# Pairwise interactions: bf16 split products scaled by v v^T, against float32 Gram matrices of x*v

## The edit

Each batch's block is now made as a Gram matrix in float32. The matrix v is repeated and turned once, so that each 32-row quarter of the array holds v^T in 16 of its rows (vT). For a group of four batches, one float32 product with a one-hot matrix (pick) spreads the four rows of x, one to a quarter; VectorE multiplies that by vT into the sides, and eight float32 products of 16 rows (four quarters, two halves t) write the four finished blocks into four PSUM banks. ScalarE copies batches 0 and 2 to the store buffer and VectorE batches 1 and 3. Eight banks are used in turn, five to a group. The bf16 splits, the copy of the sides on ScalarE and the scaling by vv go. The linear term is one product on 128 partitions, with a second load of x (512 KB, four rows to a partition), and is stored from SyncE's queue after group 12. The first two groups are stored in smaller pieces (four of 256 KB, two of 512 KB), the others in 1 MB, again with 2 KB to a partition and batch.

```diff
+    TILE = 32
+    GROUP = P // TILE
+    GROUPS = B // GROUP
+    CHUNK = 32
+    CHUNKS = B // CHUNK
+    PER_CHUNK = CHUNK // GROUP
+    ROWS = B // P
+    LOOP = 8
+    LOOPS = GROUPS // LOOP
+    STEPS = GROUP + 1
+    BANKS = 8
+    EACH = GROUP // 2
...
-        x_sb = sb("x_sb", [PARTS * ROUND, ROUNDS * F])
-        parts = sb("parts", [PARTS * ROUND, ROUNDS * F], bf16)
-        vv = sb("vv", [P, H * F])
-        sides = sb("sides", [P, UNITS, 2, 2, F], bf16)
...
+        x_sb = sb("x_sb", [CHUNK, CHUNKS * F])
+        x_rows = sb("x_rows", [P, ROWS, F])
+        w_rows = sb("w_rows", [P, F])
+        linear = sb("linear", [P, ROWS, F])
         ident = sb("ident", [P, P])
-        pick_left = sb("pick_left", [PARTS * ROUND, ROUND, QUAD], bf16)
-        pick_right = sb("pick_right", [PARTS * ROUND, ROUND, QUAD], bf16)
+        pick = sb("pick", [CHUNK, PER_CHUNK, P])
         v_sb = sb("v_sb", [P, H, K])
-        vT = sb("vT", [K, F])
-        inter = sb("inter", [P, STEPS, STEP, H * F])
+        v_wide = sb("v_wide", [P, H, GROUP, TILE])
+        vT = sb("vT", [P, F])
+        sides = [sb(f"sides{n}", [P, F]) for n in range(2)]
+        inter = sb("inter", [P, LOOP, GROUP, H * F])
+        bank = [ctx.enter_context(nc.psum_tensor(f"bank{n}", [P, H, F], fp32)) for n in range(BANKS)]
+        def bank_at(i, pos):
+            return bank[(STEPS * i + pos) % BANKS]
...
+            def store(n, e0, e1, done):
+                rows = inter_out[n * GROUP + e0:n * GROUP + e1, :]
+                sp.dma_start(rows.rearrange("b (p f) -> p b f", p=P),
+                             inter[:, n % LOOP, e0:e1, :]).then_inc(done, DMA)
...
+            for n in range(2, GROUPS):
+                sp.wait_ge(act_moved, (n + 1) * EACH)
+                sp.wait_ge(dve_moved, (n + 1) * EACH)
+                store(n, 0, GROUP, stored[n % LOOP])
+                if n == LINEAR_AT:
+                    sp.wait_ge(linear_made, 1)
+                    sp.dma_start(linear_out.rearrange("(p c) f -> p c f", c=ROWS), linear[:, :, :]).then_inc(linear_stored, DMA)
...
-            def multiply(u, s, g, t):
-
-                rows = sides[g * QUAD:g * QUAD + TERMS, u, s, :, :]
-                return pe.matmul(pair_slot(u, 2 * s + g // 2)[:, g % 2, t * F:(t + 1) * F],
-                                 rows[:, 0, t::H], rows[:, 1, :], start=True, stop=True)
...
+            def spread_x(n, c, to):
+                pe.matmul(to, pick[:, n % PER_CHUNK, :], x_sb[:, c], start=True, stop=True).then_inc(spread, 1)
+            def spread_next(r, i):
+                c = r + (i + 1) // PER_CHUNK
+                spread_x(i + 1, bass.ds(c * F, F), bank_at(i, 0)[:, 0, :])
+            def make_group(r, i, first, last):
+                n = r * LOOP + i
+                more = not (last and i == LOOP - 1)
+                if more:
+                    if first and i == 1:
+                        pe.wait_ge(pick_ready, 2)
+                    if first and i == PER_CHUNK - 1:
+                        pe.wait_ge(x_loaded, DMA)
+                    spread_next(r, i)
+                pe.wait_ge(sides_ready, n + 1)
+                for t in range(H):
+                    for e in range(GROUP):
+                        if t == 0:
+                            if e == 0 and not (first and i < 2):
+                                pe.wait_ge(act_moved, (n - 1) * EACH)
+                            if e == 1 and not (first and i < 2):
+                                pe.wait_ge(dve_moved, (n - 1) * EACH)
+                            if e == 3 and not (first and i < 1):
+                                pe.wait_ge(act_moved, n * EACH - 1)
+                        elif e == GROUP - 1 and more and not (first and i < 1):
+                            pe.wait_ge(dve_moved, n * EACH - 1)
+                        rows = slice(e * TILE, e * TILE + K)
+                        mm = pe.matmul(bank_at(i, 1 + e)[:, t, :], sides[i % 2][rows, t::H], sides[i % 2][rows, :],
+                                       start=True, stop=True)
+                        if t == H - 1:
+                            mm.then_inc(made, 1)
+            pe.wait_ge(v_repeated, 1)
...
-                act.activation(sides[:, u, :, :, :].rearrange("p s a f -> p s (a f)"),
-                               sides_slot((u - 1) % UNITS)[:, :, :], ACT.Copy).then_inc(sides_ready, 1)
+            def move_group(r, i, first):
+                n = r * LOOP + i
                 if not first:
+                    act.wait_ge(stored[i], r * DMA)
+                    if i == 0:
+                        act.wait_ge(early_stored, 4 * DMA)
+                for e in (0, 2):
+                    act.wait_ge(made, n * GROUP + (e + 1))
+                    act.activation(inter[:, i, e, :], bank_at(i, 1 + e)[:, :, :].rearrange("p t f -> p (t f)"),
+                                   ACT.Copy).then_inc(act_moved, 1)
...
-                        dve.tensor_tensor(inter[:, s, 2 * k:2 * k + 2, :],
-                                          pair_slot(s // 2, 2 * (s % 2) + k)[:, :, :], vv_twice,
-                                          ALU.mult).then_inc(pair_scaled, 1)
+            dve.memset(v_wide[:, :, :, :], 0.0).then_inc(v_zeroed, 1)
+            dve.memset(pick[:, :, :], 0.0).then_inc(pick_zeroed, 1)
+            dve.wait_ge(v_zeroed, 1)
+            dve.wait_ge(v_loaded, DMA)
+            dve.tensor_copy(v_wide[:, :, :, 0:K], v_sb[:, :, :].rearrange("p h (a k) -> p h a k", a=1)
+                            .to_broadcast([P, H, GROUP, K])).then_inc(v_repeated, 1)
+            dve.wait_ge(turned, 1)
+            dve.tensor_copy(vT[:, :], TURNED[:, 0, :]).then_inc(vT_ready, 1)
+            dve.wait_ge(vT_ready, 1)
+            dve.wait_ge(spread, 1)
+            dve.tensor_tensor(sides[0][:, :], bank_at(-1, 0)[:, 0, :], vT[:, :], ALU.mult).then_inc(sides_ready, 1)
+            def next_sides(r, i, first):
+                n = r * LOOP + i
+                dve.wait_ge(spread, n + 2)
+                if not (first and i == 0):
+                    dve.wait_ge(made, n * GROUP)
+                dve.tensor_tensor(sides[(i + 1) % 2][:, :], bank_at(i, 0)[:, 0, :], vT[:, :], ALU.mult).then_inc(sides_ready, 1)
+            def move_group(r, i, first, last):
+                n = r * LOOP + i
+                if not (last and i == LOOP - 1):
+                    next_sides(r, i, first)
+                if not first:
+                    dve.wait_ge(stored[i], r * DMA)
+                    if i == 0:
+                        dve.wait_ge(early_stored, 4 * DMA)
+                for e in (1, 3):
+                    dve.wait_ge(made, n * GROUP + (e + 1))
+                    dve.tensor_copy(inter[:, i, e, :],
+                                    bank_at(i, 1 + e)[:, :, :].rearrange("p t f -> p (t f)")).then_inc(dve_moved, 1)
...
...
```

More of the change, by code:

```diff
@@ L87, in pairwise_interactions @@
         x_first_loaded = sem("x_first_loaded")
-        x_rest_loaded = sem("x_rest_loaded")
+        x_loaded = sem("x_loaded")
+        x_rows_loaded = sem("x_rows_loaded")
         ident_zeroed = sem("ident_zeroed")
-        picks_zeroed = sem("picks_zeroed")
         ident_ready = sem("ident_ready")
-        picks_ready = sem("picks_ready")
-        vT_turned = sem("vT_turned")
+        pick_zeroed = sem("pick_zeroed")
+        pick_ready = sem("pick_ready")
+        turned = sem("turned")
         vT_ready = sem("vT_ready")
[L95 to L103, removed]
+        spread = sem("spread")
         sides_ready = sem("sides_ready")
-        pair_made = sem("pair_made")
-        pair_scaled = sem("pair_scaled")
-        step_stored = [sem(f"step_stored{s}") for s in range(STEPS)]
+        made = sem("made")
+        act_moved = sem("act_moved")
+        dve_moved = sem("dve_moved")
+        stored = [sem(f"stored{j}") for j in range(LOOP)]
         early_stored = sem("early_stored")
@@ L120, in _ @@
             sp.dma_start(v_sb[:, :, :], v.rearrange("(h p) k -> p h k", p=P)).then_inc(v_loaded, DMA)
[L121 to L145, removed]
@@ new lines, in _ @@
+            sp.wait_ge(act_moved, 1)
+            store(0, 0, 1, early_stored)
+            sp.wait_ge(dve_moved, 1)
+            store(0, 1, 2, early_stored)
+            sp.wait_ge(act_moved, 2)
+            store(0, 2, 3, early_stored)
+            sp.wait_ge(dve_moved, 2)
+            store(0, 3, 4, stored[0])
+            sp.wait_ge(act_moved, 3)
+            sp.wait_ge(dve_moved, 3)
+            store(1, 0, 2, early_stored)
+            sp.wait_ge(act_moved, 4)
+            sp.wait_ge(dve_moved, 4)
@@ new lines, in _ @@
+            store(1, 2, 4, stored[1])
+            for n in range(2, GROUPS):
[5 more added lines that the diff above has]
+                    sp.dma_start(linear_out.rearrange("(p c) f -> p c f", c=ROWS), linear[:, :, :]).then_inc(linear_stored, DMA)
+            sp.wait_ge(linear_stored, DMA)
@@ L150, in _ @@
+            sp.wait_ge(early_stored, 4 * DMA)
+            for i in range(LOOP):
```

(151 more changed lines are left out.)

43 lines of the change are left out of this document (7 added, 36 removed).

## What the kernel has to compute

```python
linear = w * x
vv = v @ v.T
inter = jnp.einsum('bi,bj,ij->bij', x, x, vv)
return jnp.concatenate([linear, inter.reshape(B, -1)], axis=1)
```

## Where the time went without the edit

| what | before |
|---|---|
| time, median of 3 runs (lowest to highest) | 346.78 us (346.74 to 347.24) |
| span of the profiled execution | 345.2 us |
| VectorE busy | 301.9 us (87%) |
| TensorE busy | 147.8 us (43%) |
| ScalarE busy | 67.5 us (20%) |
| GpSimd busy | 42.5 us (12%) |
| moved by DMA, HBM written | 136.41 MB, 134.74 MB |
| chain that ended last | SyncE's queue 59%, VectorE 18%, DMA 8% |

### Its profile

One profiled execution on the slowest core, in us unless ns is written; L12 is line 12 of the kernel. 1 busy time (PEld: TensorE's weight loads), 2 busy tenths in 40 slices (PEclk: granted clock), 3 DMA queues, 4 the chain that ended last, 5 costly groups with the idle time before them and its releaser, 6 DMA issues.

```text
span 345.2 us, 4371 instructions
## 1 busy us (share of the span) xinstructions
PE 147.8 (43%) x1286; PEld 47.1 (14%) x1286; DVE 301.9 (87%) x264; ACT 67.5 (20%) x67; POOL 42.5 (12%) x40
## 2 busy tenths in 40 slices
PE   4645554454444444444444444444444444443100
PEld 2211111111111111111111111111111111111000
DVE  4999999999999999998998998998998998998800
ACT  3321122222221221221221221221221221221000
POOL 5699980000000000000000000000000000000000
DMA  7999999999999999999999999999999999999997
GB/s 154 328 408 405 408 407 357 408 408 408 409 408 408 408 409 409 408 408 409 408 408 408 408 410 408 408 408 409 408 408 408 409 408 408 408 408 407 408 408 274
DMA packets 69747, 136.41 MB, mean 395 GB/s; under 512 B 2512, under 2 KB 4080, under 8 KB 69744
## 3 DMA queue, kind: packets, MB, share of 16 engines
q1 hardware_dynamic: 69456, 135.75, 102.4%
q0 software_dynamic: 144, 0.52, 0.6%
q10 hardware_dynamic: 144, 0.10, 0.1%
HBM read 1.62 MB, written 134.74 MB: 395 GB/s over the span
## 4 chain that ended last, share of the span: by engine, by line
SPq 59%; DVE 18%; DMA 8%; issue 7%; DVEq 1%; PE 1%; ACT 0%
SPq L137 57%; DVE inter L338 18%; DMA out_dram<-inter 8%; SPq L136 1%; DMA v_sb<-in_L_rec_v_dram 1%; DVEq L52 1%; SPq L143 0%; DVEq L335 0%; DVE parts L316 0%; DVE parts L321 0%; PE slot L211 0%; PE slot L247 0%; ACT sides L289 0%; PE slot L199 0%; DVEq L337 0%
## 5 line engine op out<-in xcount | busy, mean ns | idle before, releaser
L338 DVE TENSOR_TENSOR inter<-slot,vv 128x1024 f32<-128x1024 f32 x256 | 297.9, 1219 | 22.1 <-DMA out_dram<-inter 19.9
L211 PE MATMUL slot<-sides 9*128 9x256 bf16 x1024 | 79.2, 402 | 125.9 <-DVE inter L338 125.0
L297 ACT ACTIVATE sides<-slot 128x1024 bf16<-128x1024 f32 x63 | 64.5, 1024 | 241.9 <-PE slot L199 241.9
L199 PE MATMUL slot<-parts,pick_left 96*128 (+1 forms) x128 | 52.1, 407 | 45.2 <-DVE inter L338 44.5
L199 PE MATMUL slot<-parts,pick_right 96*128 (+1 forms) x128 | 53.9, 421 | 0.0
L211 PEld LDWEIGHTS slot<-sides 9*128 9x128 bf16 x1024 | 18.2, 105 | 187.0 <-DVE inter L338 110.8
L199 PEld LDWEIGHTS slot<-parts,pick_left 96*128 96x128 bf16 x128 | 16.3, 127 | 79.6 <-DVE inter L338 38.2
L199 PEld LDWEIGHTS slot<-parts,pick_right 96*128 96x128 bf16 x128 | 17.0, 133 | 4.0
L184 POOL TENSOR_TENSOR linear<-x_sb,w_sb 32x768 f32<-32x768 f32 x5 | 9.0, 1798 | 0.0
L175 POOL TENSOR_TENSOR rest<-x_sb,parts 64x768 f32<-64x768 f32 x5 | 8.2, 1636 | 0.4
L180 POOL TENSOR_TENSOR rest<-rest,parts 32x768 f32<-32x768 f32 x5 | 8.2, 1632 | 0.4
(11 more groups left out here) (17 smaller groups left out, 7.3 us busy)
## 6 DMA issues: line engine op xcount, KB each, us to landing
out_dram<-inter SPq DMA_DIRECT2D x124, 1024.0 KB, 13.4
out_dram<-inter SPq DMA_DIRECT2D x8, 512.0 KB, 3.4
x_sb<-in_r_x_dram SPq DMA_DIRECT2D x3, 480.0 KB, 7.0
out_dram<-linear POOLq DMA_DIRECT2D x1, 512.0 KB, 10.3
x_sb<-in_r_x_dram ACTq DMA_DIRECT2D x2, 32.0 KB, 2.0
x_sb<-in_r_x_dram SPq DMA_DIRECT2D x1, 32.0 KB, 2.3
w_sb<-in_L_rec_w_dram ACTq DMA_DIRECT2D x1, 32.0 KB, 3.3
v_sb<-in_L_rec_v_dram SPq DMA_DIRECT2D x1, 16.0 KB, 2.2
```

The costliest lines, as they stand in the source:

```text
L199: mm = pe.matmul(to[:, s, side * F:(side + 1) * F], pick[:, e:e + STEP, :].rearrange("p e k -> p (e k)"), parts[:, bass.ds(r * F, F)], sta ...
L211: return pe.matmul(pair_slot(u, 2 * s + g // 2)[:, g % 2, t * F:(t + 1) * F], rows[:, 0, t::H], rows[:, 1, :], start=True, stop=True)
L297: act.activation(sides[:, u, :, :, :].rearrange("p s a f -> p s (a f)"), sides_slot((u - 1) % UNITS)[:, :, :], ACT.Copy).then_inc(sides_re ...
L338: dve.tensor_tensor(inter[:, s, 2 * k:2 * k + 2, :], pair_slot(s // 2, 2 * (s % 2) + k)[:, :, :], vv_twice, ALU.mult).then_inc(pair_scaled, 1)
```

## Timing with the edit

Slower: a run takes 2.0% more time than it did.

The changed kernel takes 354.05 us (353.91 to 354.27, four runs) against 346.85 us before in the same comparison: a ratio of 1.020, 95% interval 1.0182 to 1.0219, so it is slower by 7.2 us. The spans of the profiled executions, 352.0 and 345.2 us, differ by 6.8 us.

What follows compares the result with a forecast made beforehand. The prediction took the kernel as bound by its stores from 17 us on, 329 us for 128 groups at 408 GB/s; a shorter lead-in and the linear store bring about 1 us, giving 345.7 us, range 342.8 to 353.

Steps and rivals of the forecast that it cites:

- the 128 groups 329 us, whatever the engines do below that: Store stream from 17 us on: at 408 GB/s four batches take 2.57 us, so 128 groups take 329 us.
- a TensorE-bound kernel: Float32 quarters do not overlap: 18 instructions make 4.3 us a group, near 560 us; no separate chance, slower overall 0.37.
- TensorE's cost per group: Nine float32 products a group: about ten instruction times, 4.8 us at 1.2 GHz, 2.4 us or less at 2.4 GHz.
- The lead-in: Time before the first store: near 9.5 us instead of 10.11; with the linear store from 128 partitions, about 1 us gained.
- The copies: Per group, ScalarE's two copies take 1.2 us, VectorE's two with the product of the sides about 1.6 us; not limiting.

## Review

### Why the prediction was wrong

It forecast 345.7 us, a gain of 1 us, and 353 us at most; the kernel took 354.05 us, 7.2 us more than before.

The main cause is this: of the sixteen DMA engines that carry the stores one runs slower than the others, and it gets slower with the number of instructions that the engines run. It shows in the sixteen completions of each store: the last falls further behind the first from store to store. The change raised TensorE's instructions, products and weight loads, from 20 to 36 per store of four batches, and this lag rose from 0.024 to 0.083 us a store. With each product of the kernel before cut in two, 36 instead of 20 TensorE instructions and nothing else altered, that kernel went from 346.86 to 352.15 us (lag 0.064 us a store); with each batch's two products made as one of twice the width, 20 instead of 36 in the same TensorE time, the changed kernel went from 354.05 to 349.65 us (0.047 us).

**The step that failed: "the 128 groups 329 us, whatever the engines do below that".** The forecast took the store stream as a constant, 408 GB/s, and asked of the engines only that they stay under 2.57 us a group of four batches; what their instructions cost the stores it put at nothing. They did stay under, at 2.56 us. But 408 GB/s is what sixteen engines move together, and a store needs all of them. Fifteen kept their pace; the last fell back until it trailed by 8.8 us, and then the others were held up too. These dips in the rate cost 3.3 us, the longer tail of one engine 4.1 us, and slower first stores 0.6 us, against 1.1 us gained by an earlier start: 6.8 us of span. The kernel before showed the seed of it: its last engine already trailed by 3.25 us at the end.

That the others are held up because a full queue takes a new store only as the slowest engine makes room is argued, not isolated. In the six kernels whose transfers dipped the lag topped out at 7.9 to 8.9 us; in the two without dips it stayed at 6.5 us (wide products) and 3.4 us (before). In the changed kernel no copying engine waited for a store to land, so the ring of store buffers did not hold it up. Issuing a store took 0.37 us in the median over the whole run, and 2.47 us from 248 us on, with a longest of 4.48 us; but slow issuing alone is no sign of dips, as in the kernel before it took 2.22 us in the median.

**The rival named in the prediction, a TensorE-bound kernel, did not happen either, though the chain that ended last is 94% TensorE.** With the wide products TensorE kept its 329.8 us of busy time and the kernel was 4.4 us faster; with the spread of x and the sides made only once, which takes TensorE's work from 2.56 to 1.71 us a group, the copies waited for stores and the kernel still took 350.67 us. Where two paces lie within half a per cent of each other, the chain follows the one that never idles.

**TensorE's cost per group was missed in two steps that cancelled.** The prediction had the halves of a float32 product hold the queue, about ten instruction times a group, and TensorE rise to 2.4 GHz, for 2.4 us. The trace shows six steps of 0.427 us, 2.56 us; that the two come so close is luck. The quarters overlap fully, sixteen instructions in four steps; the Trainium skill ("TensorEngine Tiling (Array Packing)", Key Properties) says that different tiles can execute weight loads and products in parallel, and the trace agrees. And TensorE stayed at the 1.2 GHz level, at which products of 256 bf16 columns started 0.21 us apart in the kernel before: a float32 instruction of 256 columns took 629 ns in the median in the kernel before, in the first microseconds, and 629 ns in the median over all 320 us after, with a granted clock of 1.00 in every window. The Trainium skill ("TensorE: Matmul & The Clock Gate", Part 1) has a busy array run at 2.4 GHz; here an array without a gap did not, and the measurement decides. Had the overlap been as poor as the prediction took it, ten such steps would have made 4.3 us a group (an estimate), and the kernel TensorE-bound by far.

**The lead-in was right at first, and half of it was lost.** About 1 us was forecast; the first store is issued at 9.08 us instead of 10.11 (9.5 was the estimate), and the first four batches land 1.07 us earlier. After 20 stores 0.5 us of that is left. **The copies were about right:** ScalarE's two took 1.08 us instead of 1.2, VectorE's share 1.29 + 0.41 = 1.7 us instead of 1.6, both far below 2.57 us.

**What stays open.** The price of an instruction is much the same in three comparisons: 16 TensorE instructions more cost 0.040 us of lag a store in the kernel before, 16 fewer took off 0.036 us in the changed one, and five one-element ScalarE copies cost 0.012 us, so 0.0023 to 0.0025 us each. A semaphore increment on each of these five copies cost 0.006 us, 0.0012 us each. Counted over all that the trace holds, the waits, register operations and branches of the engines' queues too, 0.0025 and 0.0012 us account for most of the rest (an estimate from these runs). From the kernel before to the changed one there are 19.0 instructions and five semaphore steps a store more: 0.054 us of the 0.059 measured. With the spread made only once there are 8.9 and two fewer: 0.025 of 0.029 us. With the stores issued in a loop instead of written out there are 3.1 instructions more: 0.008 of 0.008 us. The largest remainder is that of the wide products against the kernel before, 0.016 of 0.022 us.

What takes the slow engine's time the records do not name. An obvious rival was not tried: the recording of the profile. The trace holds a record of each instruction and of each semaphore step, and these are what has a price here. Each timed execution on record has a span like the profiled one's, so none is known to have run unrecorded, and whether an unrecorded execution has the lag, and the 7.2 us, is not shown.

It is not the instruction fetches that the trace lists. The Trainium skill ("Runtime: NRT & Kernel Launch", Instruction fetch mechanics) says that an engine's sequencer fetches its code by DMA in blocks of 16 KB; the trace agrees so far as it lists three such packets, and it lists three of 8 KB besides. Two steps of 0.6 to 0.7 us in the lag fall beside fetches of 8 KB, at 100 and 264 us; with the stores in a loop these steps vanished and the time fell by 0.2 us.

### What to carry to other kernels

- This kernel, bound by its stores, was bound by its slowest DMA engine. Look at the tail: microseconds at about a sixteenth of the rate (here 36 and 20 GB/s of 408), or dips while stores are queued, suggest that one engine lags, and then instructions may not be free even on an engine that waits: here 16 more TensorE instructions per megabyte, in the same busy time, cost 5.3 us of 347. Before carrying this price elsewhere, measure it in an execution without the profile's recording.
- A chain of 94% on one engine does not make it the limit when a second resource has nearly the same period. Take the time of the suspect, or its instructions, away one at a time.

### What the runs showed of the hardware that was not expected

- Float32 products of 16 rows in four quarters run fully side by side: sixteen instructions of 629 ns each start in four steps of 0.427 us.
- TensorE, without a gap for 320 us, stayed at the 1.2 GHz level.
- Some 2 KB packets take longer than 84 ns, 375 of about 23,900 against 156 before; the excess sums to 0.086 us a store against 0.024 us, close to the lag of the slowest engine in all eight kernels.
- That lag goes with the instructions of all engines (about 0.0025 us each) and with their semaphore steps (about 0.0012 us each), in the executions on record.
